# The opening of an eight-core token, attention and expert kernel: other first loads, small matmuls between the first norms

## The chip, the cores and the metric

The kernel runs on all eight cores of one Trainium2 chip. Each core takes eight of the 64 sequences and has its own copy of the weights; the cores exchange nothing. The time is the device time in microseconds (us) of the slowest core. A core has five engines with instruction queues of their own: TensorE (PE, matmuls; PEld is its weight load), VectorE (DVE), ScalarE (ACT), GpSimd (POOL) and SyncE (SP, which here only issues DMAs). Each works through its instructions in order, and they wait for one another through semaphores. DMAs are issued by SP, ACT and POOL and run on sixteen DMA engines of the core.

## The reference

A batch of images is cut into patches and projected, text tokens are appended, and three layers follow:

```python
h = tok(x, W, b, pos_emb)                 # 64 sequences, 16 image tokens, 256 features
h = jnp.concatenate([h, txt], axis=1)     # + 128 text tokens = 144 tokens
h = h + attn(_layernorm(h))               # 16 heads of 16, softmax, output projection, + its input
h = h + ffn(_layernorm(h))                # second attention (16 heads of 64, RoPE, causal), then 8 experts, top 2, and a shared one
```

with the first attention as

```python
qkv = (jnp.einsum('bnd,ed->bne', x, qkv_w) + qkv_b).reshape(b, n, H, 3 * HD)
attn = jax.nn.softmax(jnp.einsum('bhqd,bhkd->bhqk', q, k) * SCALE, axis=-1)
out = jnp.einsum('bhqk,bhkd->bhqd', attn, v)
return jnp.einsum('bnd,ed->bne', out, fc_w) + fc_b + x
```

## The kernel before

The work is laid out by hand, one function per engine inside `build`; the order in which these call the stage functions is the order of each engine. There are four stages: E (embedding), A (first attention), B (second attention), M (experts). A runs as a pipeline over the eight sequences (s); before its loop it fills the pipeline with the normalisation and projection of the first three.

For each sequence n the steps of A are: GpSimd adds the two halves of the features (`add_tiles`, L609), TensorE multiplies by a matrix of 1/256 for the mean (`mean`, L311), VectorE subtracts it (`centre`, L458) and squares, GpSimd adds the squares (L621), TensorE forms the variance (`var`, L318), ScalarE takes logarithm and exponential (`inv_std`, L555 and L557), VectorE multiplies (`normalise`, L465), TensorE projects queries and keys (`project_qk`, L330: two halves, eight matmuls in float32, each shown as two records). ScalarE adds the bias (`qk_out`, L564).

The scores are computed in bfloat16 from three parts of each number. ScalarE casts the first part (`first_part`, L572), GpSimd takes the rest, ScalarE casts the second, GpSimd the third (`third_part`, L639). SyncE's `stack` writes the parts to a buffer in memory (spill, L277) and reads them back in another layout as rows 0 to 95 of a stack (L282), one of three `stacks` tiles. Rows 96 to 127 hold, on the query side, the row maxima, spread by VectorE (`spread_max`), and on the key side, fixed "owner rows": ones where a row belongs to a head, over all 144 tokens. They never change, so they are written once into each of the three stacks. `scores_t` needs them.

`first_part` of sequence n waits until the first spill of sequence n - 1 has landed, since there is one tile for it. ScalarE's order puts it ahead of the second half of the bias (`qk_out(n, 1)`), and the first scores wait for that half of the third sequence.

The embedding (L115, 12 matmuls) waits for its weights. The addition of bias and position (L124) waits for the position table `e_pos`. After the third sequence's projection come the first scores (L368), VectorE's maxima (L495) and the small operations that split them (L506 to L512). In the loop, `fc` (L450) is the output projection, and `divide` (L645) the division by the softmax sums. Two products of weights of the second attention (L813, L824) stand between the first projections on TensorE.

## Time and profile before

| | |
|---|---|
| median of 3 runs | 421.72 us (421.26 to 423.32) |
| the profiled execution | 418.99 us |
| its span, slowest core (core 3) | 417.2 us (the eight cores: 415.2 to 417.2) |
| busy share of the span | PE 87%, DVE 58%, ACT 54%, POOL 39% |
| chain that ended last | PE 41%, issue 17%, DVE 14%, ACT 12%, POOL 12%, DMA 2% |
| a read of a stack, issue to landing | 3.8 us (median of 48) |
| a spill write, issue to landing | 2.8 us (median of 32) |

The profile is that of one execution. "Span" runs from the first to the last instruction of a core. The chain is followed back from the last instruction to what released each step. The line of the granted clock has 40 slices of 10.4 us and reads 9, 5, 9, 6, 5 tenths of full speed in the first five and nine or more in nearly all after them: TensorE runs at the lower level of its clock for about half of the first 52 us.

In the timelines a row gives the start, the duration, engine and line, the operation, output and inputs, and how many instructions are merged in it; in brackets how long the engine idled before it and what ended that.

### The profile page before, as it was taken

Reading aid. Unit: us, or ns where it says so; the run is one execution under the profiler, and the core shown is the slowest. Engines: PE = TensorE matmul, PEld = TensorE weight load, DVE = VectorE, ACT = ScalarE, POOL = GpSimd, SP = SyncE. Lnnn points to the kernel's source line nnn. Section 1 sums busy time; section 2 is a strip of 40 time slices with the busy share of each in tenths; the row PEclk is TensorE's granted clock in tenths of the full one; section 3 lists DMA queues with packets and bytes.
Section 4 is the critical chain, followed back from the end, with each engine's and each line's share of the span. In section 5 each row is a group of like instructions: output and inputs, shape, how many; then the busy total and the mean of one; then the engine's idle time right before and its main releaser. Section 6 shows DMA issues by size and latency. Waiting matters only on the chain.

```text
span 417.2 us, 9937 instructions; the slowest of 8 cores (415.2 to 417.2 us)
## 1 busy us (share of the span) xinstructions
PE 362.3 (87%) x3776; PEld 310.0 (74%) x3776; DVE 243.3 (58%) x679; ACT 226.2 (54%) x513; POOL 163.9 (39%) x193
## 2 busy tenths in 40 slices
PE   4477589888898788999999899998799999999996
PEld 4465467676675567878787778776678989998996
DVE  5163679888888828456575757563642443544433
ACT  1154166768756645567676767676554453343331
POOL 2255345565433516251715242433402633442331
PEclk9596599999999789999999999999989999999999
DMA  7968855644550222434333332313000000100101
GB/s 174 302 145 175 159 165 131 134 109 89 111 133 0 51 66 61 97 108 121 78 120 81 113 85 70 90 26 96 19 2 2 2 0 2 38 2 0 39 1 38
DMA packets 22527, 33.73 MB, mean 81 GB/s; under 512 B 5916, under 2 KB 14012, under 8 KB 22480
## 3 DMA queue, kind: packets, MB, share of 16 engines
q1 hardware_dynamic: 20896, 31.84, 30.0%
q0 software_dynamic: 864, 0.85, 1.6%
q8 instruction: 30, 0.49, 0.5%
q10 hardware_dynamic: 720, 0.41, 0.5%
q14 instruction: 17, 0.14, 0.1%
HBM read 18.54 MB, written 5.90 MB: 59 GB/s over the span
## 4 chain that ended last, share of the span: by engine, by line
PE 41%; issue 17%; DVE 14%; ACT 12%; POOL 12%; DMA 2%; ACTq 0%; POOLq 0%; DVEq 0%
PE psum L1433 10%; PE psum L1458 5%; PE psum L996 3%; DMA e_pos<-in_pos 2%; POOL b_roped_lo L1221 2%; PE psum L450 2%; ACT b_stack_b L1160 2%; PE psum L330 2%; DVE m_up L1476 1%; POOL a_rest L633 1%; POOL b_x L1210 1%; PE psum L875 1%; PE psum L968 1%; POOL a_part L639 1%; ACT b_rz L1191 1%
## 5 line engine op out<-in xcount | busy, mean ns | idle before, releaser
L1433 PE MATMUL psum<-m_xn,m_up 128*128 128x384 f32 x324 | 61.5, 339 | 0.0
L1433 PEld LDWEIGHTS psum<-m_xn,m_up 128*128 128x128 f32 x324 | 56.2, 188 | 0.9 <-issue 0.6
L1629 POOL TENSOR_TENSOR m_hidden<-m_hidden,m_hidden 128x384 fp32r<-128x384 f32 x26 | 26.9, 1034 | 57.8 <-ACT m_hidden L1608 57.8
L1608 ACT ACTIVATE m_hidden<-m_hidden 128x384 fp32r<-128x384 f32 x26 | 13.6, 525 | 46.8 <-DVE m_hidden L1544 41.0
L1541 DVE TENSOR_TENSOR m_gated<-psum,m_silu 128x384 f32<-128x384 f32 x23 | 12.8, 558 | 40.2 <-PE psum L1433 25.8
L1215 POOL TENSOR_TENSOR b_with_cos<-b_raw,b_rope_cos 128x720 f32<-128x720 f32 x8 | 13.7, 1714 | 56.2 <-ACT b_raw L1142 56.2
L1458 PE MATMUL psum<-m_hidden,m_down 128*128 128x384 f32 x156 | 31.2, 336 | 0.0
L592 ACT ACTIVATE a_prob<-psum 128x576 f32<-128x576 f32 x32 | 20.8, 649 | 14.6 <-PE psum L420 14.2
L330 PE MATMUL psum<-a_xn,a_wqk 128*128 128x144 f32 x128 | 22.9, 336 | 5.4 <-DVE a_xn L465 3.1
L1458 PEld LDWEIGHTS psum<-m_hidden,m_down 128*128 128x128 f32 x156 | 27.5, 188 | 0.0
L495 DVE TENSOR_REDUCE a_nmax<-psum 128x4 f32<-128x576 f32 x32 | 24.1, 754 | 3.7 <-PE psum L377 3.1
L330 PEld LDWEIGHTS psum<-a_xn,a_wqk 128*128 128x128 f32 x128 | 20.1, 225 | 7.0 <-issue 4.6
L1232 POOL TENSOR_TENSOR b_ot<-b_ouz,b_rz 128x576 f32<-128x576 f32 x8 | 14.7, 1843 | 26.1 <-ACT b_rz L1193 26.1
L1176 ACT ACTIVATE b_prob<-psum 128x512 f32<-128x512 f32 x32 | 18.9, 591 | 9.2 <-PE psum L944 9.2
L1069 DVE TENSOR_REDUCE b_nmax<-psum 128x4 f32<-128x512 f32 x32 | 21.2, 681 | 2.2 <-PE psum L904 2.1
L875 PE MATMUL psum<-b_xr,b_wq_rope 128*128 128x144 f32 x128 | 17.8, 292 | 2.6 <-DVE b_xr L1031 2.1
L633 POOL TENSOR_TENSOR a_rest<-a_qk,a_part 128x288 f32<-128x288 f32 x16 | 11.8, 738 | 20.8 <-ACT a_part L572 20.8
L1160 ACT ACTIVATE b_stack_b<-b_stacks 128x512 bf16<-128x512 f32 x32 | 18.2, 616 | 2.2 <-DMA b_stacks<-b_roped_lo 2.2
L939 PE MATMUL psum<-b_stacks,b_roped_hi 128*128 128x512 f32 x32 | 19.3, 603 | 0.0
L875 PEld LDWEIGHTS psum<-b_xr,b_wq_rope 128*128 128x128 f32 x128 | 16.1, 190 | 3.9 <-DVE b_xr L1031 3.2
L858 PE MATMUL psum<-b_xr,b_wq_nope 128*128 128x144 f32 x128 | 17.5, 290 | 1.2 <-ACT a_probrem L593 0.8
L1601 ACT ACTIVATE m_silu<-psum 128x384 f32<-128x384 f32 x27 | 13.1, 486 | 9.9 <-PE psum L1433 9.8
(249 smaller groups left out, 1002.0 us busy)
## 6 DMA issues: line engine op xcount, KB each, us to landing
a_stacks<-a_spill SPq DMA_DIRECT2D x48, 144.0 KB, 3.8
a_spill<-a_part SPq DMA_DIRECT2D x32, 144.0 KB, 2.8
b_stacks<-b_nope SPq DMA_DIRECT2D x64, 72.0 KB, 2.0
b_stacks<-b_roped_hi SPq DMA_DIRECT2D x32, 72.0 KB, 2.0
b_stacks<-b_roped_lo SPq DMA_DIRECT2D x32, 72.0 KB, 2.1
m_raw_up<-in_up SPq DMA_DIRECT2D x4, 512.0 KB, 4.5
m_raw_down<-in_down SPq DMA_DIRECT2D x4, 256.0 KB, 4.5
h<-in_txt SPq DMA_DIRECT2D x2, 448.0 KB, 7.3
```

The costliest lines, as they stand in the source:

```text
L330: mm = pe.matmul(ps[:, qk_bank(n, which), t * T:(t + 1) * T], wqk[:, k, 2 * which + t, :], xn[n % STAGES][:, k, :], start=(k == 0), stop=( ...
L495: dve.tensor_reduce(nmax[:, 0, HPG * g:HPG * g + HPG].rearrange("p (b j) -> p b j", b=2), two_heads(b).rearrange("p b (j k) -> p b j k", j ...
L592: act.activation(prob[g % 2][:].rearrange("p (b j) q -> p b (j q)", b=2), two_heads(b), ACT.Exp, scale=HD1 ** -0.5)
L858: mm = pe.matmul(ps[:, first_bank(n) + g // 2, (g % 2) * T:(g % 2 + 1) * T], wq_nope[:, k, g, :], xr[:, k, :], start=(k == 0), stop=(k == ...
L875: mm = pe.matmul(ps[:, first_bank(n) + g // 3, (g % 3) * T:(g % 3 + 1) * T], w, xr[:, k, :], start=(k == 0), stop=(k == DT - 1))
L939: pe.matmul(b, roped_hi[p][:, GROUPS, 0:P], q, start=False, stop=False)
L1069: dve.tensor_reduce(nmax[:, HPG * G:HPG * G + HPG], ps[:, G % 2, :].rearrange("p (m k) -> p m k", m=HPG), AX.X, ALU.max, negate=True).then ...
L1160: act.activation(stack_b[:, own, :], places(p)[:, own, 0:P].bitcast(F32), ACT.Copy).then_inc(sem["cast"], 1)
L1176: act.activation(prob_of(s, G)[:], ps[:, 4 + G % 2, :].rearrange("p (m q) -> p m q", m=HPG), ACT.Exp, scale=0.125).then_inc(sem["exp"], 1)
L1433: mm = pe.matmul(gu[b][w][:, 0:width], up_parts[a][:, i, k, w, :], xn_parts[p][x][:, k, :], start=(j == 0 and k == 0), stop=(j == 2 and k ...
L1458: mm = pe.matmul(y[t][:, 0:width], down_parts[a][:, i, t * P:(t + 1) * P], hidden_parts[b][x][:], start=(i == 0 and j == 0), stop=(i == AL ...
L1629: pool.tensor_tensor(hidden_parts[b][1][:], hidden[b][:], hidden_parts[b][0][:].bitcast(F32), ALU.subtract).then_inc(sem["lo"], 1)
```

## The change

There are four edits.

1. Owner rows. Three DMAs of GpSimd, 144 KB each, that wrote the owner rows into the three stacks are removed (`load_owner`). A table of 32 x 16 numbers (`owner`) is loaded instead, first among GpSimd's tables, and ScalarE copies it into each stack, repeated over the 144 tokens (`spread_owner`): three instructions of 32 x 2304. ScalarE waits for all five tables ahead of them.
2. Output weights and text. `fcw` and `fcb` leave `load_weights` and are issued behind the first sequence's stack; `fc` of sequence 0 waits for them. The text of sequences 1 to 7, two DMAs, becomes four: sequences 1 and 2 where it was, sequences 3 to 7 behind the weights of stage R.
3. In `stack`, the write of the third part is issued ahead of the wait for the first spill and of the first read.
4. `keep_running`: four matmuls of 128x128, float32, of a constant with itself, whose result nobody reads, after the embedding, after the first mean and after the first variance.

```diff
+    owner = sb("a_owner", [P, HPG, GROUPS], BF16)
...
-        own = slice(0, 1) if i == 0 else slice(1, seqs)
+        own = (slice(0, 1), slice(1, 3), slice(3, seqs))[i]
...
-        for dst, name in ((wv, "wv"), (bv, "bv"), (half, "half"), (fcw, "fcw"), (fcb, "fcb")):
+        for dst, name in ((wv, "wv"), (bv, "bv"), (half, "half")):
             sp.dma_start(dst[:], dram[name]).then_inc(sem["weights"], 16)
+
+    def load_fc_weights(sp):
+
+        for dst, name in ((fcw, "fcw"), (fcb, "fcb")):
+            sp.dma_start(dst[:], dram[name]).then_inc(sem["w_fc"], 16)
...
-        for dst, src in ((ident[:], dram["ident"]), (quadrant[:], dram["quadrant"]), (place[:], dram["place"]),
-                         (keys_rem[SPLIT * HD1:], dram["owner_rem"])):
+        for dst, src in ((owner[SPLIT * HD1:], dram["owner"]), (ident[:], dram["ident"]), (quadrant[:], dram["quadrant"]),
+                         (place[:], dram["place"]), (keys_rem[SPLIT * HD1:], dram["owner_rem"])):
             pool.dma_start(dst, src).then_inc(sem["tables"], 16)
 
-    def load_owner(pool, i):
-
-        pool.dma_start(blocks(i)[SPLIT * HD1:, :, 1], dram["owner"]).then_inc(sem["owner"], 16)
+    def spread_owner(act, i):
+
+        own = slice(SPLIT * HD1, P)
+        act.activation(blocks(i)[own, :, 1], spread(owner[own], 3, T), ACT.Copy).then_inc(sem["owner"], 1)
...
+        sp.wait_ge(sem["c3"], 2 * n + 2)
+        write(2, 2)
 
 
         need_all(sp, (sem["spill0"], 32 * (n + 1)), (sem["st"], GROUPS * (n + 1 - STAGES)))
         read(0, 0, 0)
-        sp.wait_ge(sem["c3"], 2 * n + 2)
-        write(2, 2)
         sp.wait_ge(sem["spill1"], 16 * (n + 1))
...
+    def keep_running(pe, times):
+
+        for _ in range(times):
+            pe.matmul(ps[:, MAX_BANK, 0:P], ones_avg[:], ones_avg[:], start=True, stop=True)
...
                 R.load(sp)
+                A.load_text(sp, 2)
                 for s in range(seqs):
                     A.stack(sp, s)
+                    if s == 0:
+                        A.load_fc_weights(sp)
...
                 pe.wait_ge(const, 1)
+                A.keep_running(pe, 4)
                 A.mean(pe, 0)
+                A.keep_running(pe, 4)
                 A.var(pe, 0)
+                A.keep_running(pe, 4)
                 pe.wait_ge(a_sem["w_qk"], A.W_QK)
...
                 act.wait_ge(const, 2)
+                act.wait_ge(a_sem["tables"], A.TABLES)
+                for i in range(A.STAGES):
+                    A.spread_owner(act, i)
                 A.inv_std(act, 0)
...
                 A.add_tiles(pool, 1)
-                for i in range(A.STAGES):
-                    A.load_owner(pool, i)
                 A.rest_one(pool, 0, 0)
```

What stands in each engine's row. ScalarE, from its second issue on to the first bias of queries (L555 and L557 are the first inverse deviation), before:

```order
L106 DMA e_bias<-in_tok_b 128x2
L107 DMA e_pos<-in_pos 128x32
L2211 ACT_TABLE_LOAD
L555 ACTIVATE a_ln_var<-psum,eps 128x144
L557 ACTIVATE a_rstd<-a_ln_var 128x144
L564 ACTIVATE a_qk<-psum,a_bqk 128x144 x2
```

and now:

```order
L106 DMA e_bias<-in_tok_b 128x2
L107 DMA e_pos<-in_pos 128x32
L2234 ACT_TABLE_LOAD
L273 ACTIVATE a_stacks<-a_owner 32x2304 x3
L570 ACTIVATE a_ln_var<-psum,eps 128x144
L572 ACTIVATE a_rstd<-a_ln_var 128x144
L579 ACTIVATE a_qk<-psum,a_bqk 128x144 x2
```

The three copies stand between the load of the function table and the first logarithm, which is now L570.

TensorE, from the embedding to the first projection, before:

```order
L115 MATMUL psum<-e_patches,e_weights 128x128 x12
L311 MATMUL psum<-a_xs,ones_avg 128x144
L318 MATMUL psum<-a_sqs,ones_avg 128x144
L330 MATMUL psum<-a_xn,a_wqk 128x144 x8
L311 MATMUL psum<-a_xs,ones_avg 128x144
```

and now:

```order
L115 MATMUL psum<-e_patches,e_weights 128x128 x12
L331 MATMUL psum<-ones_avg 128x128 x4
L319 MATMUL psum<-a_xs,ones_avg 128x144
L331 MATMUL psum<-ones_avg 128x128 x4
L326 MATMUL psum<-a_sqs,ones_avg 128x144
L331 MATMUL psum<-ones_avg 128x128 x4
L343 MATMUL psum<-a_xn,a_wqk 128x144 x8
L319 MATMUL psum<-a_xs,ones_avg 128x144
```

The mean is now L319, the variance L326 and the projection L343; each has four matmuls of `ones_avg` ahead of it.

SyncE, from the last weights of A to the second sequence's stack, before:

```order
L250 DMA a_half<-in_half 128x2
L250 DMA a_fcw<-in_fcw 128x512
L250 DMA a_fcb<-in_fcb 128x2
L245 DMA h<-in_txt 128x7x128 x2
L703 DMA b_wqn_t<-in_wqn_t 128x1024
L703 DMA b_wkb_diag<-in_wkb_diag 128x512
L703 DMA b_wkb_t<-in_wkb_t 128x128
L703 DMA b_wo_n<-in_wo_n 128x1024
L277 DMA a_spill<-a_part 128x576 x3
L282 DMA a_stacks<-a_spill 16x2x2304
L277 DMA a_spill<-a_part 128x576
L282 DMA a_stacks<-a_spill 16x2x2304 x5
```

and now:

```order
L252 DMA a_half<-in_half 128x2
L246 DMA h<-in_txt 128x2x128 x2
L720 DMA b_wqn_t<-in_wqn_t 128x1024
L720 DMA b_wkb_diag<-in_wkb_diag 128x512
L720 DMA b_wkb_t<-in_wkb_t 128x128
L720 DMA b_wo_n<-in_wo_n 128x1024
L246 DMA h<-in_txt 128x5x128 x2
L285 DMA a_spill<-a_part 128x576 x4
L290 DMA a_stacks<-a_spill 16x2x2304 x6
L257 DMA a_fcw<-in_fcw 128x512
L257 DMA a_fcb<-in_fcb 128x2
L285 DMA a_spill<-a_part 128x576 x4
```

`a_fcw` and `a_fcb` moved from ahead of the text to between the first and the second stack; the text went from seven sequences to two, with five behind `b_wo_n`; the four spill writes of a stack now stand together.

## Rows read from the trace of the kernel before

**Rows 1.** Chain of waits, core 3, first 80 us: start us, us, what
```profile
2.62 8.67 DMA e_pos<-in_pos
...
17.38 2.27 PE psum L330 x8
```

**Rows 2.** Timelines of core 3 and core 0, L450 and L645: start us, us, what
```profile
65.67 1.25 PE L450 MATMUL psum<-a_ot,a_fcw 128*128 128x144 f32 x8 [0.58 <-POOL a_ot L645]
...
144.48 0.79 POOL L645 TENSOR_TENSOR a_ot<-a_ou,a_rz 128x288 f32<-128x288 f32 x1 [4.97 <-ACT a_rz L600]
...
64.71 1.25 PE L450 MATMUL psum<-a_ot,a_fcw 128*128 128x144 f32 x8 [0.57 <-POOL a_ot L645]
...
143.55 0.79 POOL L645 TENSOR_TENSOR a_ot<-a_ou,a_rz 128x288 f32<-128x288 f32 x1 [4.96 <-ACT a_rz L600]
```

**Rows 3.** Windows, core 3: window, its us, busy us by engine, clock, DMA, GB/s
```profile
12.00:17.00 5.00, 1.66 (x4) 1.00 (x4) 1.14 (x3) 0.70 (x2) 0.97 (x2) 0.50 1.03 318
```

**Rows 4.** Timeline of PE, core 3, opening
```profile
4.68 4.96 PE L115 MATMUL psum<-e_patches,e_weights 128*128 128x128 f32 x24 [4.68 <-DMA e_weights<-in_tok_w]
...
12.64 0.82 PE L311 MATMUL psum<-a_xs,ones_avg 128*128 128x144 f32 x2 [3.00 <-POOL a_xs L609]
...
15.06 0.85 PE L318 MATMUL psum<-a_sqs,ones_avg 128*128 128x144 f32 x2 [1.60 <-POOL a_sqs L621]
...
17.38 4.18 PE L330 MATMUL psum<-a_xn,a_wqk 128*128 128x144 f32 x16 [1.47 <-DVE a_xn L465]
...
24.45 1.95 PE L813 MATMUL psum<-b_wkb_diag,b_wqn_t 128*128 128x128 f32 x16
```

**Rows 5.** Timeline of PE, L330 on core 0, then core 5
```profile
32.27 4.21 PE L330 MATMUL psum<-a_xn,a_wqk 128*128 128x144 f32 x16 [1.62 <-DVE a_xn L465]
...
32.39 2.23 PE L330 MATMUL psum<-a_xn,a_wqk 128*128 128x144 f32 x16 [1.62 <-DVE a_xn L465]
```

**Rows 6.** Timeline of POOL, core 3, issues of the last two tables
```profile
2.51 0.55 POOL L261 DMA_DIRECT2D a_place<-in_place  x1
...
3.04 0.54 POOL L261 DMA_DIRECT2D a_keys_rem<-in_owner_rem  x1
```

**Rows 7.** DMA issues, core 3, same tables: KB, us to landing
```profile
a_keys_rem<-in_owner_rem POOLq DMA_DIRECT2D x1, 32.0 KB, 7.6
...
a_place<-in_place POOLq DMA_DIRECT2D x1, 4.0 KB, 6.7
```

**Rows 8.** DMA issues, core 1, last table
```profile
a_keys_rem<-in_owner_rem POOLq DMA_DIRECT2D x1, 32.0 KB, 8.6
```

**Rows 9.** Groups of ACT by shape: busy us, mean ns
```profile
L1152 ACT ACTIVATE b_roped_hi<-b_roped_b 128x720 fp32r<-128x720 bf16 x8 | 6.4, 803 | 0.2
...
L1135 ACT ACTIVATE b_nope<-b_nope_b 128x576 fp32r<-128x576 bf16 x8 | 5.5, 684 | 0.3
```

**Rows 10.** Timeline of ACT, core 3
```profile
16.01 0.38 ACT L555 ACTIVATE a_ln_var<-psum,eps 128x144 f32<-128x144 f32 x1 [11.42 <-PE psum L318]
...
36.13 0.44 ACT L572 ACTIVATE a_part<-a_qk 128x288 bf16<-128x288 f32 x1
```

**Rows 11.** Timeline of SP's queue, core 3
```profile
7.52 0.76 SPq L250 DMA_DIRECT2D a_fcw<-in_fcw  x1
...
8.32 0.64 SPq L250 DMA_DIRECT2D a_fcb<-in_fcb  x1
...
30.59 1.42 SPq L277 DMA_DIRECT2D a_spill<-a_part  x3
...
35.89 0.32 SPq L282 DMA_DIRECT2D a_stacks<-a_spill  x1
```

**Rows 12.** DMA queues, core 3, 17 to 25 us: packets, MB, share of 16 engines
```profile
q0 software_dynamic: 144, 0.44, 39.7%
```

**Rows 13.** Timeline of DVE, L506, core 3, then core 0
```profile
40.98 1.99 DVE L506 TENSOR_TENSOR a_nmax<-a_nmax_rem,a_quadrant 128x8 f32<-128x8 f32 x1
...
40.18 0.17 DVE L506 TENSOR_TENSOR a_nmax<-a_nmax_rem,a_quadrant 128x8 f32<-128x8 f32 x1
```

More of the change, by code:

```diff
@@ L241, in load_text @@
     def load_text(sp, i):
-        own = slice(0, 1) if i == 0 else slice(1, seqs)
+        own = (slice(0, 1), slice(1, 3), slice(3, seqs))[i]
         for d in range(DT):
-            sp.dma_start(h[:, d, own, IMG_TOK:], dram["txt"][:, d, own]).then_inc(embed_sem["small"] if i == 0 else sem["text1"], 16)
+            sp.dma_start(h[:, d, own, IMG_TOK:], dram["txt"][:, d, own]).then_inc(
+                embed_sem["small"] if i == 0 else sem[f"text{i}"], 16)
     def load_weights(sp):
-        for dst, name in ((wv, "wv"), (bv, "bv"), (half, "half"), (fcw, "fcw"), (fcb, "fcb")):
+        for dst, name in ((wv, "wv"), (bv, "bv"), (half, "half")):
             sp.dma_start(dst[:], dram[name]).then_inc(sem["weights"], 16)
+    def load_fc_weights(sp):
+        for dst, name in ((fcw, "fcw"), (fcb, "fcb")):
+            sp.dma_start(dst[:], dram[name]).then_inc(sem["w_fc"], 16)
     def load_qk_weights(sp):
@@ L395, in scores_t @@
         if s == 0 and g == 0:
-            pe.wait_ge(sem["owner"], 16 * STAGES)
+            pe.wait_ge(sem["owner"], STAGES)
         if g == 0:
@@ L440, in fc @@
     def fc(pe, s, stats, n_stats):
+        if s == 0:
+            pe.wait_ge(sem["w_fc"], W_FC)
         pe.wait_ge(sem["ot"], s + 1)
@@ L605, in add_tiles @@
             pool.wait_ge(embed_sem["embedded"], 1)
-        elif n == 1:
-            pool.wait_ge(sem["text1"], 16 * DT)
+        elif n in (1, 3):
+            pool.wait_ge(sem["text1" if n == 1 else "text2"], 16 * DT)
         need(pool, sem["mean"], n)
@@ L661, in prepare @@
         last.then_inc(sem["const"], 1)
-    W_QK, WEIGHTS, TABLES, CONST = 16 * 2, 16 * 5, 16 * 4, 2
+    W_QK, WEIGHTS, W_FC, TABLES, CONST = 16 * 2, 16 * 3, 16 * 2, 16 * 5, 2
     stage = Parts()
-    stage.load_qk_weights, stage.load_owner, stage.W_QK, stage.STAGES = load_qk_weights, load_owner, W_QK, STAGES
+    stage.load_qk_weights, stage.load_fc_weights, stage.spread_owner, stage.W_QK, stage.STAGES = (
+        load_qk_weights, load_fc_weights, spread_owner, W_QK, STAGES)
+    stage.keep_running = keep_running
     stage.load_text, stage.load_weights, stage.load_tables, stage.stack, stage.mean = (
@@ L1803, in host_layouts @@
     owner = (np.arange(Q)[:, None, None] % HEADS == head).astype(np.float32)[..., None]
-    f["owner"] = np.broadcast_to(owner, (Q, HPG, GROUPS, T))
+    f["owner"] = owner[..., 0]
     f["owner_rem"] = owner * (np.arange(Q) < REM).astype(np.float32)
@@ L1810 @@
     "e": "weights0 weights1 weights2 small product embedded ",
-    "a": "nm3 krem rows ou_even ou_odd w_qk owner weights tables const text1 xs mean xc sq sqs var lnv rstd xn res q qk c1 r1 c2 c3 spill0 "
+    "a": "nm3 krem rows ou_even ou_odd w_qk owner weights w_fc tables const text1 text2 xs mean xc sq sqs var lnv rstd xn res q qk c1 r1 c2 c3 spill0 "
          "spill1 spill2 stack0 stack1 stack2 v vout s max nm1 nm2 nmt nt st exp pv z lnz rz ot fc h1 ",
@@ L1868, in _ @@
                 R.load(sp)
+                A.load_text(sp, 2)
                 for s in range(seqs):
                     A.stack(sp, s)
+                    if s == 0:
+                        A.load_fc_weights(sp)
                     if s == 2:
```

## Prediction

> **What bounds the kernel now.** First the spans and the chain of waits. The slowest core's profiled span is 417.2 us, and this execution took 418.99 us; the median of the timed runs is 421.72, 2.73 above it, and I carry this distance over. In its first 80 us the chain shows a lone line in front of everything: nothing can start before the position table has landed at 11.3 us, and from there on the work hops from engine to engine one small operation at a time, with the first projection of queries and keys (L330) as its largest piece [rows 1]. So the opening is a latency chain, and all four edits of the change are in it.
>
> Whether it is worth anything depends on what carries a shift to the end. The timelines of two cores answer that. On core 3 the first output projection (L450) starts at 65.67 and the division of the last sequence (L645) at 144.48, 78.81 us later; on core 0 it is 64.71 and 143.55, 78.84 us later [rows 2]. The two cores are 0.96 us apart at the start of that stretch and 0.93 at its end: nothing in the loop absorbs a late start or gives one away. I count a shift of the opening in full.
>
> Next the clock. Between 12 and 17 us the granted clock of TensorE is 0.50, the lower level of 1.2 GHz, and the engine works 1.66 of 5 us [rows 3]. The timeline shows why it has little to do: after the embedding (until 9.64) it has two matmuls at 12.64 and 15.06, then waits for the layer norm, and starts L330 at 17.38, which takes 4.18 us [rows 4]. The same 16 records took 2.23 us on core 5 at 32.39 and 4.21 on core 0 at 32.27 [rows 5]: the clock is worth 1.95 us each time L330 is on the path.
>
> **The change part by part.**
>
> *Owner rows.* Three DMAs of 144 KB leave GpSimd's queue, at about 18 us. Their saving on GpSimd is nothing: its next operation waits for ScalarE anyway. In their place ScalarE waits for all five small tables and then makes three copies of 32x2304 in front of its first real work, the logarithm of the variance. This is the term that decides, in three steps.
> (a) When the tables are there. The last of them is issued at 3.04 and needs 7.6 us, so it lands at 10.64; the one ahead of it is issued at 2.51 and lands 6.7 us later at 9.2 [rows 6, 7]. One more DMA now stands in front: at least 0.54 us (the issue), at most 1.4 us (the distance of those two landings). On core 1 the last table needs 8.6 us [rows 8], so 11.6 there if issued alike. So the copies start between 11.2 (core 3, least) and 13.0 (core 1, most); I take 11.8, nearer to core 3, whose time is the kernel's.
> (b) How long they take. No row has so many columns. From 576 to 720 columns a copy out of bf16 grows from 684 to 803 ns [rows 9], 0.83 ns a column; 2304 columns are 803 + 1584 x 0.83 = 2.1 us. Three are 6.3, somewhat less where they overlap: I take 6.1. Upper bound: all columns at the 720-column row's mean of 1.12 ns, 3 x 2.57 = 7.7. Lower bound: no fixed part at all, 3 x 2304 x 0.826 ns = 5.7.
> (c) What waits. ScalarE takes its instructions in order, and L555 starts today at 16.01, released by TensorE [rows 10]. The copies end at 11.8 + 6.1 = 17.9. Delay 1.9 us; bounds 0.9 (11.2 + 5.7) and 4.7 (13.0 + 7.7). Everything behind L555 on the chain, the normalisation and L330 among it, moves by this. L330 then starts at 19.3.
>
> *Matmuls to keep TensorE running.* Twelve more, 0.24 us each at the upper clock (L813: 16 records, eight matmuls, in 1.95 us) and 0.41 at the lower (embedding: twelve in 4.96) [rows 4]. The first four end by 11.3, before the mean is ready at 12.64. The second four can end at 15.1 and hold the variance for 0.1 us at most where ScalarE is late by more. The third four begin at 15.9 and end between 16.9 and 17.6; L330 cannot start before 19.3. Their cost is nothing; the cover is ScalarE's delay, and without it they would hold L330 by up to 0.2 us. Their gain is the open term, between nothing and 1.95 us. The owner copies spoil it: between the third four and L330 the engine now idles for 1.7 to 2.4 us, in a stretch where it works less than half the time, and between 12 and 17 us, with 1.66 of 5 us of work, it has no full clock today [rows 3]. The edge is sharp: cores 0 and 5 had done the same work before L330, and one came with the clock, one without [rows 5]. I take 0.3 us of gain, near nothing, since the idle time has moved behind the matmuls that should fill it.
>
> *Output weights and late texts behind.* Two loads (fcw, fcb) leave SyncE's queue at 7.52 and text of five sequences goes behind the next stage's weights. The first wait that is shortened is GpSimd's for the second sequence's text, which is followed by its wait for ScalarE: no gain on the path. The two loads now stand ahead of the second sequence's spill writes (30.59). They issued in 0.76 and 0.64 us [rows 11]; 0.9 to 1.4 us later for those writes, and 256 KB in front of them in the queues, 0.8 us at the 318 GB/s of the opening [rows 3]. What waits for them: the landing of the first spill, which releases SyncE's read at 35.89 and, in the same moment, ScalarE's first part of the third sequence at 36.13 [rows 10, 11]. The slack is 0.24 us. Against it stands the relief from the owner DMAs: GpSimd's queue took 39.7% of the sixteen engines' time between 17 and 25 us for 0.44 MB [rows 12], just where the first spill (22.75) begins. With them gone I expect the first stack 0.5 to 2 us earlier against its own start. The two about cancel: 0, bounds -0.5 and +2.2.
>
> *Third part written ahead of the first read.* The same instructions in another order. On the second and third stack the write no longer waits for the first spill's landing and the last reads come up to 1.5 us sooner; but the first stack has slack already: its last read is issued before 30.59 and lands about 3.8 us later, by 34.4, while ScalarE at 36.13 is still at work on the third sequence's projection [rows 10, 11], which TensorE's first scores wait for. Nothing.
>
> *Sum.* +1.9 (ScalarE) - 0.3 (clock) + 0 (queues) = +1.6 us. This execution's 418.99 becomes 420.6; with 2.73 on top 423.3 us. On known bounds alone: 0.9 - 1.95 - 0.5 = -1.6, and 4.7 + 2.2 = +6.9, the ends of which would need every term at its edge.
>
> **The rivals.**
>
> *The clock is held.* The matmuls are long enough, and TensorE comes to L330 at 2.4 GHz. For it: the first four follow the embedding at once, and core 5 kept its clock over a thin stretch. Against it: core 0, and the new idle time. Price -1.95 on L330, +0.9 to +1.9 for ScalarE: 420.7 to 421.7, say 421.1. The Trainium skill (TensorE: Matmul & The Clock Gate, What's actually happening) holds that "activity releases the throttle": by it the added matmuls would do their work, and this rival is what it makes of the change. The same page (Why this matters for your kernels) warns of gaps between bursts, and by that rule the gap before L330 takes the clock back, which is my forecast.
>
> *The clock comes back later (slower).* Place: TensorE from L330 of the first sequence to L813. Today the clock rises in L330's last part, so that L813 takes 1.95 us. If L330 starts at 19.3 after an idle time, the rise can fall behind L813, which would then take 3.9; it stands ahead of the second sequence's L330 (26.25, released by the normalisation at about the same time), so +1.95 on top of +1.9: 425.5 us. Against it: the added matmuls should shorten the way back. It decides from the point where L813 begins at the lower clock.
>
> *The second sequence's spill is late (slower).* If the relief is small, the 0.24 us of slack are gone and ScalarE waits 1 to 1.5 us at 36 to 39 us: 424.6 us. For it: the small slack. Against it: the 39.7% above.
>
> *A stall of VectorE goes.* At 40.98 a product of eight columns (L506) takes 1.99 us on core 3, while GpSimd works, and 0.17 on core 0 at 40.18 [rows 13]. Another alignment of the two could free the slowest core: -0.5 to -1.5, with the held clock 419.3. The Trainium skill (SBUF, two separate sides) calls the port that VectorE and GpSimd share an exclusive lock, held for the whole instruction; the trace agrees, 1.99 us against 0.17. Nothing in the change turns it one way.
>
> **How the numbers follow.** Forecast (ScalarE late, clock little changed) 0.45, own range 422.0 to 425.0; clock held 0.20; clock back later 0.13; spill late 0.10; stall gone 0.07; else 0.05. A measurement of this kernel tells about 0.5%, 2.1 us, from no change. Faster than 419.6: the stall's case, a quarter of the held clock, some of the rest: 0.15. Slower than 423.8: both slow cases and a quarter of the forecast's: 0.35. Within: 0.50. The range 420.0 to 425.6 leaves some 2 in 10 out.
>
> **What would show it.** ScalarE: three copies of 2.1 us from about 11.8, L555's successor starting near 17.9 instead of 16.01. TensorE: L330 at about 19.3 and over 3 us long; if 2.2, the clock was held. L813's duration: 1.95 or toward 3.9. SyncE: the first read of the second stack at 35.9 plus the shift, no more. GpSimd's queue almost empty between 17 and 25 us. The forecast is wrong if the copies end before 16 us, which needs tables at 10 us or copies of 1.6 us, or if a late start is absorbed before 65 us.

## The result and the profile after

The changed kernel takes 423.97 us in the median of 17 runs (from 422.51), the kernel before, on the same chip, 421.26 (17 runs, from 419.25). The ratio is 1.0076, 95% interval 1.0054 to 1.0099: slower by 0.8%, which is 3.2 us; between the medians it is 2.7 us. The ratios, intervals and means over cores in this document leave out the executions in which the cores of one die ran at a lower granted clock and took longer (3 of 17 here, 2 of 17 of the kernel before), while the two medians are over all. The forecast was 423.3 with a range of 420.0 to 425.6, so the time is inside, but the likeliest of its three classes was "within 0.5%" (0.50), and what came is another one, "slower" (0.35). Against the kernel before the forecast had +1.6 us; measured is 1.7 times that by the medians and twice that by the ratio.

The profiled execution took 425.72 us, and its slowest core 423.9, the fastest 416.6; before the three were 418.99, 417.2 and 415.2. It is 1.75 us above its kernel's median and the one of before 2.3 below, so the two traces lie further apart than the kernels do, and the delay of a single core is to be read with that in mind. The cores have moved apart, which matters further down. The chain of waits of the slowest core of after, core 2 (start us, us, what), begins with another line than [rows 1]:

```profile
3.53 11.72 DMA a_keys_rem<-in_owner_rem
...
15.34 6.14 ACT a_stacks L273 x3
...
21.50 0.39 ACT a_ln_var L570
...
22.88 2.27 PE psum L343 x8
```

Before, the position table stood here until 11.3 us and L330 began at 17.4. Now the last of the five small tables stands here until 15.3 us, then ScalarE's three copies, and the projection (now L343) begins at 22.9. The same on core 3, the core of most rows shown of before. ScalarE's timeline (start us, us, engine, line, operation, in brackets the idle time before):

```profile
12.93 6.14 ACT L273 ACTIVATE a_stacks<-a_owner 32x2304 bf16<-32x2304 bf16 x3 [8.26 <-DMA a_keys_rem<-in_owner_rem]
19.09 0.38 ACT L570 ACTIVATE a_ln_var<-psum,eps 128x144 f32<-128x144 f32 x1
...
39.60 0.44 ACT L587 ACTIVATE a_part<-a_qk 128x288 bf16<-128x288 f32 x1 [0.50 <-DMA a_spill<-a_part]
```

The first row is the three copies, 2.10 us each. The logarithm that started at 16.01 [rows 10] starts at 19.09, right behind them. ScalarE waits for nothing of TensorE there any more; TensorE waits for it. The last row is the first part of the third sequence (L572 before, at 36.13 [rows 10]); it now waits 0.50 us for a spill.

TensorE on core 3:

```profile
10.80 1.11 PE L331 MATMUL psum<-ones_avg 128*128 128x128 f32 x8
12.37 0.51 PE L319 MATMUL psum<-a_xs,ones_avg 128*128 128x144 f32 x2 [0.46 <-POOL a_xs L624]
12.71 1.05 PE L331 MATMUL psum<-ones_avg 128*128 128x128 f32 x8
...
14.83 1.05 PE L331 MATMUL psum<-ones_avg 128*128 128x128 f32 x8
20.46 4.18 PE L343 MATMUL psum<-a_xn,a_wqk 128*128 128x144 f32 x16 [4.58 <-DVE a_xn L480]
...
27.46 1.95 PE L830 MATMUL psum<-b_wkb_diag,b_wqn_t 128*128 128x128 f32 x16
```

The added matmuls (L331) run at 1.11, 1.05 and 1.05 us for four, 0.26 to 0.28 each, and the mean takes 0.51 where it took 0.82 [rows 4]: the clock is up. Then come 4.58 us of idle time, and L343 takes 4.18 us, exactly as before. The windows say when the clock went (window, its length, busy us of PE, PEld, DVE, ACT, POOL, granted clock, DMA share, GB/s):

```profile
12.00:17.00 5.00, 2.81 (x20) 2.43 (x20) 0.91 (x2) 4.08 (x3) 1.29 (x3) 1.00 0.95 265
17.00:20.40 3.40, 0.00 (x0) 0.00 (x0) 0.46 (x1) 2.77 (x4) 0.00 (x0) 0.61 0.91 272
```

Between 12 and 17 us the granted clock is 1.00, 2.4 GHz, where it was 0.50 [rows 3]; TensorE worked 2.81 us of it instead of 1.66. In the idle stretch it falls to 0.50, 1.2 GHz. This is so on all eight cores: the fall is between 16.7 and 20.3 us, and the first projection takes 3.6 to 4.2 us. TensorE is kept running up to a point 3.3 to 5.7 us ahead of the one at which it is needed. By the Trainium skill (TensorE: Matmul & The Clock Gate, Why this matters for your kernels) gaps between bursts give the clock back; the 4.58 us here did.

SyncE's queue on core 3:

```profile
28.82 3.13 SPq L290 DMA_DIRECT2D a_stacks<-a_spill  x6
32.00 0.42 SPq L257 DMA_DIRECT2D a_fcw<-in_fcw  x1
32.46 0.43 SPq L257 DMA_DIRECT2D a_fcb<-in_fcb  x1
32.94 2.72 SPq L285 DMA_DIRECT2D a_spill<-a_part  x4
39.53 2.77 SPq L290 DMA_DIRECT2D a_stacks<-a_spill  x6
```

The output weights (L257) stand between the first stack's reads and the second sequence's spill writes. These begin at 32.94, 2.35 us later than at 30.59, and the first read of the second stack at 39.53 instead of 35.89 [rows 11]. GpSimd's DMA queue, 39.7% of the engines' time between 17 and 25 us before [rows 12], is gone from that window: on core 3 SyncE's is the only one there.

### The profile page after: what moved, and what is told of

Read it like the earlier page. It is cut to its first block, busy times and chain, and to the rows that moved or that the text cites. A ratio compares the mean times of both kernels' runs of the same rounds, so it can differ in the third digit from the quotient of the medians.

```text
span 423.9 us, 9988 instructions; the slowest of 8 cores (416.6 to 423.9 us)
## 1 busy us (share of the span) xinstructions
PE 365.2 (86%) x3800; PEld 312.8 (74%) x3800; DVE 243.1 (57%) x679; ACT 232.5 (55%) x516; POOL 163.1 (38%) x191
## 4 chain that ended last, share of the span: by engine, by line
PE 38%; issue 19%; ACT 14%; DVE 14%; POOL 11%; DMA 3%; POOLq 0%; DVEq 0%; ACTq 0%
PE psum L1450 10%; PE psum L1475 5%; PE psum L1013 3%; DMA a_keys_rem<-in_owner_rem 3%; POOL b_roped_lo L1238 2%; ACT b_stack_b L1177 2%; PE psum L465 2%; PE psum L343 2%; ACT a_stacks L273 1%; DVE m_up L1493 1%; POOL a_rest L648 1%; ACT b_rz L1208 1%; POOL b_x L1227 1%; DVE b_nope L1056 1%; PE psum L985 1%
## 5 line engine op out<-in xcount | busy, mean ns | idle before, releaser
L343 PE MATMUL psum<-a_xn,a_wqk 128*128 128x144 f32 x128 | 22.9, 336 | 9.6 <-DVE a_xn L480 7.3
L607 ACT ACTIVATE a_prob<-psum 128x576 f32<-128x576 f32 x32 | 20.8, 649 | 15.1 <-PE psum L433 14.8
L343 PEld LDWEIGHTS psum<-a_xn,a_wqk 128*128 128x128 f32 x128 | 20.1, 225 | 11.1 <-issue 8.6
L648 POOL TENSOR_TENSOR a_rest<-a_qk,a_part 128x288 f32<-128x288 f32 x16 | 11.8, 735 | 28.3 <-ACT a_part L587 28.3
L956 PE MATMUL psum<-b_stacks,b_roped_hi 128*128 128x512 f32 x32 | 18.6, 582 | 0.0
L918 PE MATMUL psum<-b_masks,ident 128*128 128x512 bf16 x32 | 12.3, 383 | 7.3 <-ACT b_stack_b L1177 5.6
```

The costliest lines, as they stand in the source:

```text
L343: mm = pe.matmul(ps[:, qk_bank(n, which), t * T:(t + 1) * T], wqk[:, k, 2 * which + t, :], xn[n % STAGES][:, k, :], start=(k == 0), stop=( ...
L607: act.activation(prob[g % 2][:].rearrange("p (b j) q -> p b (j q)", b=2), two_heads(b), ACT.Exp, scale=HD1 ** -0.5)
L956: pe.matmul(b, roped_hi[p][:, GROUPS, 0:P], q, start=False, stop=False)
```

## The experiments

Twelve kernels, in three groups of four, each group on a chip of its own and timed there against the kernel before. The table has the ratio with its interval; the mean of the eight cores' spans, as a difference to the same mean of the kernel before in the same group (its standard error is 0.1 to 0.3 us); and three milestones of one profiled execution as means over the eight cores: the first logarithm on ScalarE, the first projection's length, and the start of the first scores on TensorE (before: 15.8, 4.1, 37.8; changed kernel: 18.8, 4.0, 40.8). These single executions lie between 2.4 us under (keep_only) and 3.5 us over (own_no_matmuls) their kernel's median, so that a difference of a microsecond in a milestone proves little by itself. For the change itself the spans of every run of the kernel before were not kept; in its profiled execution the mean core stands at 420.1 us, in that of the kernel before at 416.1. The first group is owner_only, owner_undone, copies_in_gaps and own_table; the second keep_only, own_no_matmuls, own_fc_late and own_two_parts; the third the other four. The diffs show the lines that matter; declarations and semaphore counts that go with them are left out.

| kernel | ratio | 95% interval | mean core | logarithm | projection | scores |
|---|---|---|---|---|---|---|
| the change | 1.0076 | 1.0054 to 1.0099 | - | 18.8 | 4.0 | 40.8 |
| owner_only | 1.0059 | 1.0034 to 1.0084 | +2.0 | 18.6 | 4.1 | 40.3 |
| owner_undone | 0.9999 | 0.9976 to 1.0022 | -0.7 | 15.6 | 2.2 | 37.1 |
| copies_in_gaps | 0.9986 | 0.9959 to 1.0014 | -2.1 | 15.2 | 2.2 | 35.5 |
| own_table | 0.9973 | 0.9947 to 0.9999 | -2.2 | 15.1 | 2.3 | 35.4 |
| keep_only | 1.0061 | 1.0035 to 1.0087 | +0.5 | 15.2 | 2.2 | 37.8 |
| after_no_matmuls | 1.0067 | 1.0041 to 1.0093 | +3.3 | 19.3 | 4.0 | 41.6 |
| own_no_matmuls | 1.0008 | 0.9985 to 1.0032 | +0.4 | 15.7 | 4.1 | 38.3 |
| own_loads_back | 0.9979 | 0.9949 to 1.0009 | -1.2 | 15.7 | 2.2 | 36.6 |
| own_third_undone | 0.9958 | 0.9931 to 0.9986 | -2.2 | 15.4 | 2.3 | 35.6 |
| own_fc_late | 0.9954 | 0.9937 to 0.9971 | -2.5 | 15.0 | 2.2 | 35.0 |
| own_two_parts | 0.9959 | 0.9937 to 0.9981 | -2.7 | 15.0 | 2.2 | 34.3 |
| own_both | 0.9945 | 0.9918 to 0.9971 | -2.5 | 15.6 | 2.2 | 35.0 |

### Is it the owner rows?

**owner_only**: the kernel before with the first edit alone.

```diff
                 act.wait_ge(const, 2)
+                act.wait_ge(a_sem["tables"], A.TABLES)
+                for i in range(A.STAGES):
+                    A.spread_owner(act, i)
                 A.inv_std(act, 0)
...
-                for i in range(A.STAGES):
-                    A.load_owner(pool, i)
```

> The kernel before with the owner rows alone changed: a small table, and three ScalarE copies behind the wait for all five tables. Theory (ScalarE comes late to the first logarithm, and nothing gives that back): the logarithm starts at 17.7 to 19 us instead of 15.3 to 16.1 on most cores, first projection 4.2 us long as before; +2 to +3 us, ratio 1.006. Rival (the text and weight loads moved behind are what slows the changed kernel, the late landing of the last table among it): ratio 1.000 to 1.002 here.

Measured 1.0059. The logarithm starts at 17.4 to 19.5 us. The first edit alone is enough for most of the loss, and the moved loads are not needed for it: the rival falls.

**owner_undone**: the changed kernel with that edit taken back.

```diff
-                act.wait_ge(a_sem["tables"], A.TABLES)
-                for i in range(A.STAGES):
-                    A.spread_owner(act, i)
...
+                for i in range(A.STAGES):
+                    A.load_owner(pool, i)
```

> The changed kernel with the owner rows as before (three DMAs of GpSimd, no copies); output weights, texts, third part and added matmuls stay. Theory: the logarithm is back at 15 to 16 us and the added matmuls now end just ahead of the first projection, so that it runs at the upper clock (2.2 us instead of 4.2) on most cores: ratio 0.994 to 0.998. Rival 1 (the added matmuls do nothing for the clock): 1.000. Rival 2 (the moved loads cost by themselves): over 1.002.

Measured 0.9999: the loss is gone, but the expected gain is not there. That is the number of the first rival, but not for its reason, for half of the theory holds: TensorE comes to the first projection with its clock on all eight cores. Core 4, TensorE and ScalarE:

```profile
17.03 2.20 PE L341 MATMUL psum<-a_xn,a_wqk 128*128 128x144 f32 x16 [0.58 <-DVE a_xn L478]
...
36.24 0.44 ACT L585 ACTIVATE a_part<-a_qk 128x288 bf16<-128x288 f32 x1 [2.45 <-DMA a_spill<-a_part]
```

2.20 us instead of 4.18. The second row is where the gain appears to go: ScalarE's first part of the third sequence waits 2.45 us for the second sequence's spill. Over the eight cores this wait is 1.2 to 3.6 us; before it was 0.2 to 1.3 us on five cores and nothing on three. The mean of the first scores moved from 37.8 to 37.1, not by the 2 us of the projection. SyncE's first read of the second stack, which leaves as this spill lands, goes out at 35.9 us in the mean, as before (36.0), so an earlier start runs into it.

### Is it the copies or their place?

**copies_in_gaps**: each copy behind one of the next three inverse deviations.

```diff
-                act.wait_ge(a_sem["tables"], A.TABLES)
-                for i in range(A.STAGES):
-                    A.spread_owner(act, i)
...
                     A.inv_std(act, n + 1)
+                    if n == 0:
+                        act.wait_ge(a_sem["tables"], A.TABLES)
+                    A.spread_owner(act, n)
```

> The changed kernel with the three copies moved: one behind each of ScalarE's next three inverse deviations, where it waits 2.1 to 3.2 us for TensorE. Theory (the place of the copies is the cost, not the copies): logarithm at 15 to 16 us, first projection at the upper clock on most cores, as in the kernel with the owner rows undone or a little better without their DMAs; ratio 0.993 to 0.998. Each copy of 2.1 us fits a gap of 2.1 us only just, so up to 0.3 us may come back. Rival (6 us more of ScalarE cost wherever they stand): 1.002 or more.

Measured 0.9986, outside the expected 0.993 to 0.998, with an interval that includes no change; the mean core is 2.1 us faster, and the rival (1.002 or more) falls. The copies, 6.4 us here since they stand one by one, cost nothing that shows when they stand where ScalarE waits anyway.

**own_table**: the copies in front, behind the owner table alone. It borrows the semaphore of the second attention's tables, whose other loads are issued from 40 us on, so that a wait for 16 is a wait for the owner table.

```diff
+        pool.dma_start(owner[SPLIT * HD1:], dram["owner"]).then_inc(first, 16)
...
-                act.wait_ge(a_sem["tables"], A.TABLES)
+                act.wait_ge(b_sem["tables"], 16)
                 for i in range(A.STAGES):
                     A.spread_owner(act, i)
```

> The changed kernel where ScalarE waits for the owner table alone, the first of the five; the copies stay in front. That table lands at 6.9 to 7.6 us in the profile, the last of the five at 11.6 to 15.3. Theory: copies from 7.6 to 13.8 us, done before the variance, and so free; ratio 0.993 to 0.998, like the copies in the gaps. Rival (the copies themselves, not the wait for the other tables, make ScalarE late): 1.004 or more.

Measured 0.9973. Core 2, the core that was worst in the profile of after, ScalarE and then TensorE:

```profile
6.99 6.14 ACT L274 ACTIVATE a_stacks<-a_owner 32x2304 bf16<-32x2304 bf16 x3 [2.59 <-DMA a_owner<-in_owner]
14.68 0.38 ACT L571 ACTIVATE a_ln_var<-psum,eps 128x144 f32<-128x144 f32 x1 [1.55 <-PE psum L327]
...
14.48 1.05 PE L332 MATMUL psum<-ones_avg 128*128 128x128 f32 x8
16.24 2.20 PE L344 MATMUL psum<-a_xn,a_wqk 128*128 128x144 f32 x16 [0.70 <-DVE a_xn L481]
```

The same 6.14 us of copies begin at 6.99 and are over before TensorE has the variance; ScalarE waits 1.55 us for it, as it should. The matmuls now end 0.7 us ahead of the projection, and this takes 2.20 us. So what costs in the change is one wait: for five tables where one is needed. It is the wait's length that decides, not the copies'. With it repaired the same change is faster than the kernel before, if by little: the interval ends at 0.9999.

The mean core gains 1.4 and 1.5 us more in these two kernels than in owner_undone, and the first scores come 1.6 and 1.7 us earlier. The difference between them and owner_undone is that the three owner DMAs are away, with a small table and ScalarE's copies in their place. Their relief is the likely reason, seen at last where the start is early enough to need it; no run removes them alone.

### What are the matmuls worth?

**keep_only**: the kernel before with the twelve matmuls.

```diff
                 pe.wait_ge(const, 1)
+                A.keep_running(pe, 4)
                 A.mean(pe, 0)
+                A.keep_running(pe, 4)
                 A.var(pe, 0)
+                A.keep_running(pe, 4)
```

> The kernel before with the twelve added matmuls alone. In the profile of the changed kernel with the owner rows undone the first projection took 2.20 us on all eight cores and ScalarE then waited 1.2 to 3.6 us for the second sequence's spill. Theory (the matmuls hold the clock, and the gain of 2 us is given back at that wait): first projection 2.2 us on most cores, the wait of ScalarE's first part of the third sequence 1.5 to 3.5 us where it was 0 to 1.3, first scores 0 to 1 us earlier; ratio 0.997 to 1.001. Rival (the gain carries through): 0.995 or less, with waits as before.

Measured 1.0061. Both theories miss. The projection does take 2.2 us on all cores, and on three cores (0, 5, 6) the first scores come 0.9 to 3.1 us earlier, at 35.6 to 35.8 us; on the other five they come at 38.5 to 40.0. Core 3, TensorE:

```profile
16.42 2.20 PE L335 MATMUL psum<-a_xn,a_wqk 128*128 128x144 f32 x16 [0.59 <-DVE a_xn L470]
...
21.81 0.51 PE L318 MATMUL psum<-a_sqs,ones_avg 128*128 128x144 f32 x2 [1.52 <-POOL a_sqs L626]
24.57 3.59 PE L819 MATMUL psum<-b_wkb_diag,b_wqn_t 128*128 128x128 f32 x16 [2.24 <-DMA b_wo_n<-in_wo_n]
27.95 2.26 PE L335 MATMUL psum<-a_xn,a_wqk 128*128 128x144 f32 x16
```

TensorE runs ahead of the weights of the second attention. They land no earlier than before (23.4 us in the mean against 23.0), it waits 2.24 us for the last of them, its granted clock falls from 1.00 to 0.50 at 24.8 us, and L819 (L813 before, 1.95 us [rows 4]) takes 3.59. Everything behind it is later on these five cores than without the matmuls. The waiting showed on four cores (0.9 to 2.3 us), a slow L819 on five. The mean over cores and runs is only +0.5 us, but the slowest core of each run is 2.5 us later than before (420.4 against 417.9), and the fastest and the slowest core of a run lie 7.1 us apart where they lay 4.1: the kernel's time is that of the unlucky core. That these waits are the whole of the 0.6% is not shown. The profiled execution took 419.61 us, 2.4 less than this kernel's median and no more than the kernel before, so it is not one of those that lose.

**after_no_matmuls**: the changed kernel without them.

```diff
-                A.keep_running(pe, 4)
                 A.mean(pe, 0)
-                A.keep_running(pe, 4)
                 A.var(pe, 0)
-                A.keep_running(pe, 4)
```

> The changed kernel without the twelve matmuls. Theory (with ScalarE late, the clock is lost again before the first projection, 3.6 to 4.2 us with them): within 0.15% of the changed kernel, ratio 1.006 to 1.010 against the kernel before. Rival (they hold part of the clock even so): 1.010 or more.

Measured 1.0067, the changed kernel had 1.0076: no difference that the intervals tell. The matmuls are worth nothing in the change, as it stands.

**own_no_matmuls**: the same three lines removed from own_table.

> The kernel whose ScalarE waits for the owner table alone, without the twelve added matmuls. Theory: first projection back to 3.8 to 4.2 us, ScalarE's wait for the spill back to 0 to 1.3 us, first scores at most 1 us later than with the matmuls; ratio 0.997 to 1.000. Rival (the matmuls are the whole of that kernel's gain): 1.001 or more.

Measured 1.0008, against 0.9973 with them, two intervals that overlap by 0.0014, but with the mean cores 2.6 us apart (+0.4, -2.2), far beyond their errors; the projection is back at 3.8 to 4.2 us. The number lies between the theory (up to 1.000) and the rival (from 1.001). The first scores come at 38.3 us instead of 35.4, more than the 1 us expected, so the account fits the rival: nothing of the gain is left. Once ScalarE is on time and the loads are light, the matmuls are the gain. ScalarE still waits 0.4 to 2.7 us for the spill without them, so that wait does not take all of it back, as I had thought after owner_undone.

### What do the moved loads do?

**own_loads_back**: own_table with text and output weights as in the kernel before.

```diff
-        own = (slice(0, 1), slice(1, 3), slice(3, seqs))[i]
+        own = (slice(0, 1), slice(1, seqs))[i]
...
                 A.load_weights(sp)
+                A.load_fc_weights(sp)
...
-                A.load_text(sp, 2)
...
-                    if s == 0:
-                        A.load_fc_weights(sp)
```

> The same kernel with output weights and all the text back where the kernel before has them; added matmuls and owner copies stay. With the matmuls alone on the kernel before, TensorE waited up to 2.3 us at 22 to 25 us for the weights of the second attention and lost its clock there (L819 1.95 to 3.7 us), ratio 1.006. Theory (the loads moved behind are what lets the earlier start through): that wait comes back on some cores, ratio 1.000 to 1.005. Rival (it was the owner DMAs alone, 0.44 MB at 18 us, that held those weights up): no wait, ratio 0.995 to 0.999.

Measured 0.9979, interval to 1.0009. The wait for the weights is back on six of eight cores, 0.5 to 1.1 us, as on core 1 (engine and line waited for: us in total, times, longest):

```profile
PE psum L831 <- DMA b_wo_n<-in_wo_n: 1.0, 1, 1.0
```

The wait came back as the theory said, but the time did not follow it: 0.9979 lies in the range of the rival (0.995 to 0.999), not in the theory's (1.000 to 1.005). The first scores come 1.3 us later than in own_table. By the ratios alone the two can't be told apart; by the milestone and the mean (-1.2 against -2.2 in own_table, and -2.2 in own_third_undone, which is of the same group) the moved loads are worth about 1 us. With the owner DMAs and the old loads together (keep_only) the wait was up to 2.3 us, which suggests that both lighten the same stretch.

**own_third_undone**: own_table with the write of the third part behind the first read again.

```diff
-        sp.wait_ge(sem["c3"], 2 * n + 2)
-        write(2, 2)
...
         read(0, 0, 0)
+        sp.wait_ge(sem["c3"], 2 * n + 2)
+        write(2, 2)
```

> The kernel whose ScalarE waits for the owner table alone, with the third part written behind the first read again. Theory (the write ahead gives nothing on the path): ratio as with it, 0.995 to 0.999, SyncE free of the first stack at the same time or up to 1 us later. Rival (it shortens the wait for the second spill): 1.000 or more and waits of ScalarE longer by 1 us.

Measured 0.9958, mean core -2.2 as with it. The third edit does nothing that shows.

### What is left at the spill?

**own_fc_late**: own_table, output weights behind the third stack.

```diff
                 for s in range(seqs):
                     A.stack(sp, s)
-                    if s == 0:
-                        A.load_fc_weights(sp)
                     if s == 2:
+                        A.load_fc_weights(sp)
                         B.load_weights(sp)
```

> The kernel whose ScalarE waits for the owner table alone, with the two output weight loads behind the third sequence's stack instead of behind the first's. Theory (the two loads ahead of the second sequence's spill are part of what ScalarE waits for): that wait, 0.4 to 2.9 us, becomes 0 to 1.5 us; ratio against the kernel before 0.994 to 0.997. Rival (the spill is late because of the first stack's reads): wait as before, ratio 0.997.

Measured 0.9954. ScalarE waits for the spill on four cores (0.2 to 1.8 us) instead of all eight (0.4 to 2.9). So the two loads were part of the wait; by the ratio the kernel is not told apart from own_table.

**own_two_parts**: own_table with a second tile for the first part.

```diff
-        need(act, sem["spill0"], 32 * n)
-        act.activation(parts[0][:, which], qk[:, which], ACT.Copy).then_inc(sem["c1"], 1)
+        need(act, sem["spill0"], 32 * (n - 1))
+        act.activation(first_parts[n % 2][:, which], qk[:, which], ACT.Copy).then_inc(sem["c1"], 1)
```

> The same kernel with the output weight loads back behind the first stack, and a second tile for the first part, so that ScalarE does not wait for the spill of the sequence before. Theory (this wait is where the held clock's gain went): no wait on a spill, first scores 1 to 2 us earlier than with one tile (33 to 35 us where they were 34.0 to 37.1), unless the first stack's reads become the limit; ratio 0.992 to 0.996. Rival (the wait only covers another one, the landing of the first stack): first scores where they were, TensorE waiting for the stack, ratio 0.997.

Measured 0.9959; the first scores at 34.3 us, 1.1 earlier than in own_table, and six cores wait for no spill in the opening. Two do, 1.0 us each, but for another part: the second part of the third sequence, at 34.9 us, which still has one tile. The theory holds for the milestone; the time of the kernel follows by 0.1%, within the interval.

**own_both**: both edits.

> The kernel whose ScalarE waits for the owner table alone, with both a second tile for the first part and the output weight loads behind the third stack. Each alone gave 0.995 to 0.996. Theory (both act on one wait, ScalarE's on the second sequence's spill): together no more than one alone, 0.993 to 0.997. Rival (two costs that add): 0.991 to 0.993.

Measured 0.9945, interval 0.9918 to 0.9971: within the first expectation; the three (0.9954, 0.9959, 0.9945) are not told apart. No core waits for a spill in the opening. The milestone is at 35.0, since the variance came 0.5 us later in this execution. All three are faster than the kernel before, and the change with the one wait repaired and the output weights moved back two stacks (own_fc_late) is the version I would keep, as it costs no memory.

## Why the prediction came out as it did

**ScalarE's three copies, the term that decides.** The mechanism is as forecast; owner_only shows it alone, and own_table takes it away with nothing but the wait changed. Length of the copies: 6.14 us against 6.1 from the slope of [rows 9], and each is 2.10. The Trainium skill (ScalarE: Activation LUTs, What ACT_TABLE_LOAD costs) gives 186 ns and 0.833 ns a column for an instruction with immediate scale and bias, an estimate of 2.105 us for these 2304 columns; the trace agrees, with 2.10. Step (a) failed: the copies were to start at 11.8, at most 13.0, and started at 11.6 to 15.3, mean 12.7. I had put one slot of the queue, 0.5 to 1.4 us, on top of the landing of one or two cores, and had leaned to core 3, one of the fastest: its last table took 7.6 us [rows 7] where the mean of the eight cores was 8.1. As fifth it took 9.1 in the mean and is issued 0.5 later, so the slot cost 1.5 us, and it varies far more from core to core than I had allowed: on core 2 the last table took 11.7 us where the rows had 7.6 and 8.6 [rows 7, 8]. Delay of the logarithm: 3.0 us in the mean, forecast 1.9, and 5.9 on core 2, beyond the upper bound of 4.7. This is the size that was missed. With the 0.3 us of clock that did not come, 3.0 us in the mean stands against the 1.6 forecast, which is the difference to the measured 2.7 to 3.2. The time itself came closer than the shift by some luck: the forecast started from a median of 421.72, and over 17 runs the kernel before has 421.26.

**The clock.** Forecast little gain, 0.3 us, because the idle time moves behind the matmuls. That was right and stronger than said: the gap is 3.3 to 5.7 us over the eight cores (4.58 on core 3) instead of 1.7 to 2.4, and the gain is nothing (after_no_matmuls). That the edge between holding and losing it is sharp was wrong for this place: in the nine kernels with the matmuls whose ScalarE was on time they held the clock into the projection, for all of its length on 70 of the 72 profiled cores (2.20 us; the other two 2.77 and 2.92), and in the changed kernel, where it was late, on none of eight. The rival "clock held" was priced as if ScalarE stayed late; in these runs the two exclude each other.

**Queues.** Forecast 0 with a rival at +1 to +1.5. The logarithm moved by 3.0 us, the first scores by 3.1: 0 it is, in the change. ScalarE now waits 0.5 to 2.8 us for the spill on all eight cores, so the slack of 0.24 us was indeed gone. Before, five cores waited there too, 0.2 to 1.3 us, and core 3, from which I had the slack, did not. That the sum is still 0 is two effects that cancelled, one of them unforeseen: the later start hid the later spill. This wait was a limit of the repaired kernels, not of this one.

**The clock back later.** It did not happen: L830 (L813 before) takes 1.95 us on all eight cores, the last row of TensorE's timeline above.

**The stall of VectorE.** It turned the other way. VectorE and then GpSimd in the changed kernel on core 0, whose product took 0.17 us before [rows 13] (L521, L506 before):

```profile
43.22 2.29 DVE L521 TENSOR_TENSOR a_nmax<-a_nmax_rem,a_quadrant 128x8 f32<-128x8 f32 x1
...
43.33 1.42 POOL L654 TENSOR_TENSOR a_part<-a_rest,a_part 128x288 bf16<-128x288 f32 x2
44.70 0.79 POOL L642 TENSOR_TENSOR a_res<-h,a_xn 128x288 f32<-128x288 f32 x1
```

2.29 us. Before, five of eight cores had this stall of about 2 us (2.0 to 2.3) on the first product and one 0.56; in the changed kernel all eight have it, and in own_table too. The interval from the first product to the second is 3.9 us on core 0 before and 5.7 after, so the three cores that had been spared lose up to 1.9 us more there. The two slowest cores of after, 2 and 4, had it already. By the Trainium skill (SBUF — State Buffer, SBUF: two separate sides) the shared port is held for the whole instruction; 2.29 against 0.17 us on the same core fits that in its direction, but not in its length. The product ends at 45.51, behind three GpSimd instructions in a row (L654 twice, L642, until 45.49), and on all eight cores of after it ends 0.01 to 0.04 us behind L642. So here VectorE seems to wait until GpSimd pauses, which it does for 0.17 us ahead of its next instruction, and not for one instruction. No run here takes GpSimd's work away to show it. The 419.3 us that the forecast gives for a freed VectorE with a held clock does not follow from its terms: 421.1 less 0.5 to 1.5 is 419.6 to 420.6.

**The third part.** Nothing, as forecast.

**Matmuls free of cost.** Right in the change and wrong as a general statement: the sum knew as cover only ScalarE's delay, and no step looked at what an earlier TensorE would meet. keep_only met the weights at 24 us, and lost. The trace of before had the warning: on cores 1, 2 and 6 L813 starts within 0.1 us of their landing.

**Carrying the shift to the end.** Through the first seven sequences of the first attention it holds almost to the last digit: in after as before the output projections follow each other at 12.87, 13.64, 13.35 us on every core. Behind them it does not, and the trace of before shows it on the very cores from which I took the rule. GpSimd's first division of the second attention on core 0, then core 3:

```profile
178.12 1.99 POOL L1232 TENSOR_TENSOR b_ot<-b_ouz,b_rz 128x576 f32<-128x576 f32 x1 [1.49 <-ACT b_rz L1193]
...
178.09 1.98 POOL L1232 TENSOR_TENSOR b_ot<-b_ouz,b_rz 128x576 f32<-128x576 f32 x1 [1.50 <-ACT b_rz L1193]
```

The 0.96 us between them at L450 [rows 2] is gone: core 3 has caught up. In own_table cores 0 and 5 stand 2.0 us apart at the first output projection (63.65 and 61.62), and end 7.5 us apart:

```profile
core 0: 418.4 us, clock 0.967
...
core 5: 410.9 us, clock 0.979
```

The expert stage, from the last division of the second attention on, takes 101.4 to 101.7 us on every core of before, after and own_table. The spread arises between the two: from the first output projection to the first division of the second attention core 0 takes 3.05 us more (115.57 against 112.52), of which 1.0 in the last distance between two output projections (18.74 against 17.75) while the six ahead of it are equal, and the seven steps from division to division take 2.45 us more (137.78 against 135.33), most of it in the first and the last. Why these steps differ from core to core, no run here settles. The forecast rested on two cores of before [rows 2], in the first attention alone. In own_table the fastest and the slowest core of a run lie 5.6 us apart, before 4.0, and the slowest core gains 1.2 us where the mean core gains 2.2; so this gain is worth 0.27% and not 0.5%.

## What to carry to other kernels

A semaphore that several loads share makes every waiter wait for the last of them: give the one that feeds early work its own, or move the work. Filling an engine to hold its clock pays only up to the moment at which it is needed, so look at what releases the next real instruction first, and then at what the engine will meet when it arrives earlier: keep_only lost 0.6%, and its TensorE ran into weights that before had landed 0.3 to 3.5 us ahead of it on five cores, though only just in time on three. When the metric is the slowest of eight cores, take landing times over all cores, the worst included, as the size of a step, and follow a shift through every stage before counting it in full.

## What the runs showed of the hardware

Small DMAs issued while the DMA engines are nearly full (a share of 1.03 between 12 and 17 us on core 3 of before [rows 3]) take long and very unequal times: the same 32 KB table needed 7.5 to 8.7 us from issue to landing on the eight cores of before, as fourth of GpSimd's tables, and 8.0 to 11.7 as fifth in after. GpSimd's queue, with 0.44 MB of owner rows, held 39.7% of sixteen engines' time between 17 and 25 us, while SyncE's queue moved 1.26 MB in 46.3%. And twelve matmuls whose result nobody reads, 0.26 us each, hold TensorE at 2.4 GHz through an opening in which it otherwise works a third of the time. What they are worth depends on the kernel around them: the kernel before loses 0.6% with them, the changed kernel gains or loses nothing, and own_table is about 0.35% faster than the same kernel without them.
